# Attention and experts on one core: batch 0 projected in float32 from unsplit weights, splits of weights moved behind it

## The chip, the cores and the metric

One core of a Trainium2 chip runs the whole program. The metric is the device time of one execution in microseconds. Engines: PE (TensorE: matrix products and transposes), DVE (VectorE), ACT (ScalarE), POOL (GpSimd) and SP (SyncE, which here only issues loads and stores).

## The reference

Eight batches of 128 tokens and 128 context rows, width 256. All is float32. Cut to what matters:

```python
q = rms_norm(layernorm(x) @ Wq.T, q_norm_w)      # 16 heads of 128
kv_in = concat([ctx, layernorm(x)])              # 256 rows of keys and values
k = rms_norm(kv_in @ Wk.T, k_norm_w)             # 4 heads of 128
v = kv_in @ Wv.T
q, k = rope(q, item_pos), rope(k, [pos, item_pos])
x = x + softmax(q k^T / sqrt(128)) v @ Wo.T      # each key head serves 4 query heads
x = x + ffn(layernorm(x))                        # top 2 of 8 experts, 16 wide each
```

## The kernel before

**Split products.** PE takes float32 operands reduced (float32r) in one pass. To keep precision, each operand is split into a high part (an ACT copy to float32r) and a low part (original minus high part, on DVE or POOL), and a product is three passes: low x high, high x low, high x high (`three`, L944 to L946). A projection of 128 rows to 512 columns has two halves of the inner dimension, so six passes. Weights are ten chunks of 128x1024: Wk, Wv, four of Wq (one for each key head's four query heads), four of Wo. Each is loaded once (512 KB, `load_w`, L287) into one of five buffers `w_raw`, and split once: `split_w` of ACT (high part, L507, by the copy at L505), then `split_w` of DVE (low part, L667, by L665) or `w_lo_pool` (L375).

**Slots.** The work goes in 32 groups, one for each batch and key head, g = 4b + s. Each engine runs a hand-written list `slot(g, n)` for each group, in a fixed order; engines meet only at semaphores. In slot n PE does: scores of group n; queries of group n+1; values of group n-1 (attention output); one projection of the next batch (`kv_unit`: context keys, token keys, context values, token values for s = 0 to 3); flips (transposes) of the first pair of probabilities; flips of the queries of n+1; output projection of n-1; flips of the second pair of probabilities. DVE makes the maxima of scores (L780) and the bias (L787), the products of queries with the rotation tables (L694), scales the first pair's probabilities (L817), and makes low parts (L665). ACT makes exponentials (L614), squares for the norms (L522) and high parts (L505). POOL adds up the rotations (L248, L249), scales the second pair's probabilities (L434), takes inverse roots as a power (L398), normalises keys (`k_norm`, L424) and makes tables (L385). Slots 0 to 8 are written out, the middle is a hardware loop, the tail is written out again.

**Head.** Ahead of slot 0 each engine has its own list for batch 0. SP issues positions, frequencies, tokens, context, Wk, norm weights, then four more weights, in one queue, and later loads each wait for the split that frees their buffer. DVE and POOL build the angles of the rotations in two parts (`first_trig`: 4 tiles of 64 columns, batches 0 and 1; `later_trig`: 12 tiles), with a three-step range reduction (`subtract_turns`, L721) and a clamp (L724); ACT makes sines and cosines (L554 to L560), the first part early, the later part last ahead of slot 0. PE starts with 28 flips (`keep_busy`, which only occupy it), then flips the normalised tokens (`x_flip`), waits for the low part of Wk, projects context keys and token keys, waits for the low part of the first Wq for queries 0, for that of Wv for values of context and tokens, and flips keys and queries. `k_norm` of both key units is on POOL. The other weights are split in the head and in slots 0 to 3: ACT does six high parts in the head and four in slots 0 to 2 (`w_late`); low parts: DVE two in the head, two in slot 0, one in slot 1 (`w_dve`), POOL two in the head and one each in slots 0, 1 and 3 (`w_pool`).

The lists that hand out the splits of the slots (L223 to L225; the key is the slot, the value the chunk and, for low parts, the count of high parts to wait for):

```python
w_late = {0: (wQ + 3, wO + 1), 1: (wO + 2,), 2: (wO + 3,)}
w_dve = {0: (wQ + 2, 5), 1: (wQ + 3, 7)}
w_pool = {0: (wO + 1, 8), 1: (wO + 2, 9), 3: (wO + 3, 10)}
```

## Time and profile before

| | us |
|---|---|
| median of 3 runs | 345.58 (345.2 to 345.95) |
| the profiled execution's own time | 347.08 |
| its span, first to last instruction | 345.4 |
| PE busy | 317.6 (92%) |
| DVE busy | 291.3 (84%) |
| ACT busy | 242.4 (70%) |
| POOL busy | 231.4 (67%) |

The mean granted clock of TensorE is 0.979 of full speed (full is 2.4 GHz, the lower level 1.2 GHz). The page cuts the span in 40 slices; each digit is the busy share in tenths:

```profile
PE   6559679999999999999999999999999999989895
DVE  4698978789989998989899998999898989787722
ACT  3549867877876778877767777678768877666501
POOL 5678999878885877667784788478857774444100
PEclk9689998999999999999999999999999999999999
DMA  4930130000100010001000100001000100010000
```

### The profile page before, as it was taken

What the parts mean: (1) busy time and instruction counts of PE and PEld (TensorE: products, weight loads), DVE (VectorE), ACT (ScalarE), POOL (GpSimd) and SP (SyncE); (2) the same over time, 40 slices, a digit from 0 to 9 for tenths busy, and PEclk for the clock granted to TensorE, in tenths of its full rate; (3) what the DMA queues carried; (4) which work ended last, traced back from release to release, by engine and by line L of the source; (5) the groups of instructions that cost most, each with busy time, mean ns of one, the idle gap of its engine ahead of it and who ended that gap; (6) DMA issues with size and microseconds to landing.
All of it is one profiled execution on the core that took longest, in us unless ns stands there. A gap on an engine that the chain in (4) does not pass through costs nothing.

```text
span 345.4 us, 6774 instructions
## 1 busy us (share of the span) xinstructions
PE 317.6 (92%) x2012; PEld 276.9 (80%) x2012; DVE 291.3 (84%) x616; ACT 242.4 (70%) x876; POOL 231.4 (67%) x344
## 2 busy tenths in 40 slices
PE   6559679999999999999999999999999999989895
PEld 5337568888988888888878888888888888777785
DVE  4698978789989998989899998999898989787722
ACT  3549867877876778877767777678768877666501
POOL 5678999878885877667784788478857774444100
PEclk9689998999999999999999999999999999999999
DMA  4930130000100010001000100001000100010000
GB/s 148 328 113 14 60 106 0 2 1 15 32 3 0 18 47 0 3 15 48 0 2 1 45 16 0 0 15 46 0 0 1 33 0 2 0 31 3 0 15 17
DMA packets 6794, 10.19 MB, mean 30 GB/s; under 512 B 1008, under 2 KB 5488, under 8 KB 6768
## 3 DMA queue, kind: packets, MB, share of 16 engines
q1 hardware_dynamic: 6768, 9.88, 9.0%
q8 instruction: 12, 0.20, 0.2%
q14 instruction: 14, 0.11, 0.1%
HBM read 8.83 MB, written 1.05 MB: 29 GB/s over the span
## 4 chain that ended last, share of the span: by engine, by line
PE 63%; DVE 13%; ACT 7%; issue 6%; POOL 4%; DVEq 0%; ACTq 0%; POOLq 0%
PE ps_tr L949 8%; PE ps_pT L949 6%; PE ps_o L944 4%; PE ps_o L946 4%; PE ps_o L945 4%; PE ps_s L944 3%; PE ps_s L946 3%; PE ps_s L945 3%; PE ps_q L944 3%; PE ps_q L946 3%; PE ps_q L945 3%; DVE qprod L694 3%; PE ps_pT L946 3%; PE ps_pT L945 3%; PE ps_pT L944 3%
## 5 line engine op out<-in xcount | busy, mean ns | idle before, releaser
L614 ACT ACTIVATE probs<-ps_s,sbias,qscale 128x256 f32<-128x256 f32 x128 | 70.9, 562 | 38.6 <-DVE sbias L787 38.5
L248 POOL TENSOR_TENSOR qrot<-qprod 128x256 f32<-128x256 f32 x31 | 22.9, 737 | 42.4 <-DVE qprod L694 42.3
L665 DVE TENSOR_TENSOR pT_lo<-ps_pT,pT_hi 128x512 fp32r<-128x512 f32 x64 | 43.6, 686 | 5.8 <-ACT pT_hi L505 5.3
L505 ACT ACTIVATE pT_hi<-ps_pT 128x512 fp32r<-128x512 f32 x64 | 38.1, 595 | 9.7 <-PE ps_pT L949 9.1
L949 PE MATMUL ps_pT<-ident,probs 128*128 128x128 f32 x256 | 39.3, 276 | 4.3 <-DVE probs L817 3.0
L434 POOL TENSOR_TENSOR probs<-probs,rsums_pool 128x512 f32<-128x512 f32 x32 | 33.9, 1059 | 12.2 <-DVE rsums_pool L898 12.0
L694 DVE TENSOR_TENSOR qprod<-ps_q,q_tab 128x1024 f32<-128x1024 f32 x32 | 39.0, 1220 | 2.8 <-PE ps_q L946 1.4
L780 DVE TENSOR_REDUCE ps_o<-ps_s 128x2 f32<-128x512 f32 x64 | 41.3, 691 | 0.0
L944 PE MATMUL ps_s<-kT_lo,qT_hi 128*128 128x256 f32 x128 | 38.9, 304 | 0.9 <-DVE qT_lo L665 0.9
L949 PEld LDWEIGHTS ps_pT<-ident,probs 128*128 128x128 f32 x256 | 30.6, 141 | 11.1 <-DVE probs L817 4.9
L944 PE MATMUL ps_o<-w_lo,aT_hi 128*128 128x256 f32 x128 | 39.4, 308 | 0.1
L946 PE MATMUL ps_o<-w_hi,aT_hi 128*128 128x256 f32 x128 | 36.5, 285 | 0.0
L945 PE MATMUL ps_o<-w_hi,aT_lo 128*128 128x256 f32 x128 | 36.3, 284 | 0.0
L946 PE MATMUL ps_s<-kT_hi,qT_hi 128*128 128x256 f32 x128 | 36.2, 283 | 0.0
L945 PE MATMUL ps_s<-kT_hi,qT_lo 128*128 128x256 f32 x128 | 36.1, 282 | 0.0
L398 POOL TENSOR_TENSOR qscale<-qve,neg_half 128x4 f32<-128x4 f32 x32 | 34.3, 1073 | 2.5
L522 ACT ACTIVATE ps_q<-ps_q 128x128 f32<-128x128 f32 x128 | 35.3, 279 | 0.0
L665 DVE TENSOR_TENSOR qT_lo<-ps_tr,qT_hi 128x512 fp32r<-128x512 f32 x31 | 21.4, 690 | 15.6 <-ACT qT_hi L505 15.2
L944 PE MATMUL ps_q<-w_lo,xT_hi 128*128 128x512 f32 x64 | 26.2, 409 | 1.9 <-POOL w_lo L375 1.7
L944 PEld LDWEIGHTS ps_o<-w_lo,aT_hi 128*128 128x128 f32 x128 | 24.4, 191 | 2.7 <-DVE aT_lo L665 1.8
L614 ACT ACTIVATION_READ_ACCUMULATOR probs<-ps_s,sbias,qscale 128x1 f32 x128 | 25.6, 200 | 0.0
L944 PEld LDWEIGHTS ps_s<-kT_lo,qT_hi 128*128 128x128 f32 x128 | 24.5, 191 | 1.4 <-issue 1.0
(168 smaller groups left out, 1004.4 us busy)
## 6 DMA issues: line engine op xcount, KB each, us to landing
w_raw<-in_weights SPq DMA_DIRECT2D x10, 512.0 KB, 4.4
x_ln<-in_x SPq DMA_DIRECT2D x8, 128.0 KB, 2.0
ctx_raw<-in_ctxT SPq DMA_DIRECT2D x8, 128.0 KB, 2.3
x_res<-in_x SPq DMA_DIRECT2D x8, 128.0 KB, 2.1
out<-later_tokens SPq DMA_DIRECT2D x8, 128.0 KB, 1.9
ffn_in_w<-in_experts_in SPq DMA_DIRECT2D x1, 136.0 KB, 8.4
...
```

What stands on the lines that cost most here:

```text
L398: g_.tensor_tensor(dst, var, neg_half[:, 0:cols], ALU.pow).then_inc(done, step)
L434: g_.tensor_tensor(probs[:, 2:4, :], probs[:, 2:4, :], rsums_pool[:, :].unsqueeze(2).to_broadcast([P, 2, KEYS]), ALU.mult).then_inc(s_pn_p ...
L505: return a_.activation(dst, src, ACT.Copy)
L522: ins = a_.activation(head, head, ACT.Square, accum_out=ss[:, h:h + 1])
L614: ins = a_.activation(probs[:, h, :], ps_s[h // 2][:, (h % 2) * KEYS:(h % 2 + 1) * KEYS], ACT.Exp, bias=sbias[:, h:h + 1], scale=qscale[:, ...
L665: return v_.tensor_tensor(dst, src, hi.bitcast(F32), ALU.subtract)
L694: return v_.tensor_tensor(out[:, :, :, :], src, by, ALU.mult)
L780: v_.tensor_reduce(smax[:, 2 * t:2 * t + 2], ps_s[t][:, :].rearrange("p (h n) -> p h n", h=2), AX.X, ALU.max, negate=True).then_inc(s_max[ ...
L944: t_.matmul(out, l_hi, r_lo, start=first, stop=False)
L945: t_.matmul(out, l_lo, r_hi, start=False, stop=False)
L946: return t_.matmul(out, l_hi, r_hi, start=False, stop=last)
L949: return t_.matmul(out, src, ident[:, :], is_transpose=True, start=True, stop=True)
```

## The change

Batch 0's eight projections (context keys, context values, token keys, token values, queries 0 to 3) multiply in float32 straight from the loaded weights, tokens and context (`project_whole`, two matmuls each). Neither the first tokens nor the first context are split. The weights are still split for the batches behind: Wk, Wv and Wo's first chunk get their high parts in the head, the other seven in slots 1 to 4. The four Wq chunks are loaded a second time for that. Buffers are now given out by two tables (whole and split use). The first context and Wk are loaded from ACT's queue. `first_trig` covers 2 tiles (batch 0), `later_trig` 14; DVE takes over the range reduction of the later part, and ACT makes its sines and cosines in the middle of the head. Batch 0's key normalisation goes from POOL to ACT (`k_norm`, four scaled copies); token keys have their own small tiles (`first_x`). PE's start-up flips are 24, and three groups of 8 stand between the flips of keys and queries. In DVE's slots the second low part of probabilities comes ahead of the weight's low part, not behind it. Cut to its core:

```diff
-        w_late = {0: (wQ + 3, wO + 1), 1: (wO + 2,), 2: (wO + 3,)}
-        w_dve = {0: (wQ + 2, 5), 1: (wQ + 3, 7)}
-        w_pool = {0: (wO + 1, 8), 1: (wO + 2, 9), 3: (wO + 3, 10)}
-        first_trig, later_trig = slice(0, 4 * HALF), slice(4 * HALF, 2 * B * HALF)
+        whole_home = {wK: 0, wQ: 1, wV: 2, wQ + 1: 3, wQ + 2: 4, wQ + 3: 3}
+        split_home = {wK: 0, wV: 2, wO: 1, wO + 1: 0, wQ + 1: 1, wO + 2: 2, wQ: 4, wO + 3: 0, wQ + 2: 3, wQ + 3: 4}
+        w_late = {1: (wO + 1, wQ + 1), 2: (wQ, wO + 2), 3: (wO + 3, wQ + 2), 4: (wQ + 3,)}
+        w_dve = {1: (wO + 1, 4), 2: (wQ, 6), 3: (wO + 3, 8)}
+        w_pool = {0: (wV, 2), 1: (wQ + 1, 5), 2: (wO + 2, 7), 3: (wQ + 2, 9), 4: (wQ + 3, 10)}
+        q_split_by = {3: (s_wlo_dve, 4), 4: (s_wlo_pool, 2), 5: (s_wlo_pool, 4), 6: (s_wlo_pool, 5)}
+        o_split_by = {1: (s_wlo_dve, 2), 2: (s_wlo_dve, 3), 3: (s_wlo_pool, 3), 4: (s_wlo_dve, 5)}
+        first_trig, later_trig = slice(0, 2 * HALF), slice(2 * HALF, 2 * B * HALF)
...
 @@ SP
-            load_ctx(slice(0, P))
-            load_w(w_order[0])
-            for c in w_order[1:RAW]:
-                load_w(c)
+            for c in (wV, wQ, wQ + 1, wQ + 2):
+                load_w(sp, c, whole_home[c])
...
+            sp.wait_ge(s_kvps, 2)
+            load_ctx(sp, slice(P, 2 * P))
+            sp.wait_ge(s_qps, 1)
+            load_w(sp, wO, split_home[wO])
...
 @@ POOL, head
-            w_lo_pool(wQ, 2)
             k_rms(2)
-            k_norm(2)
-            k_rms(4)
-            pool.wait_ge(s_kTps, 2)
-            k_norm(4)
+            k_rms(4, *first_x)
             q_scale(0)
             ln1(KV)
-            w_lo_pool(wQ + 1, 4)
-            pool.wait_ge(s_kvps, 3)
-            ctx_lo(32, 2 * KV)
+            ctx_lo(32, KV)
+            pool.wait_ge(s_trig, 4)
             k_tables(KV, 1)
 @@ ACT, head
+            def k_norm(u, krs=krs):
+                act.wait_ge(s_kadd, u)
+                act.wait_ge(s_krs, u)
+                for h in range(KV):
+                    ins = a_.activation(krot_n[:, h, :], krot[:, h, :], ACT.Copy, scale=krs[:, h:h + 1])
+                ins.then_inc(s_kn, 2)
...
+            load_ctx(act, slice(0, P))
+            load_w(act, wK, whole_home[wK])
             act.wait_ge(s_const, 4)
             a_.activation(warm[:, 0:1], half_pi[:, :], ACT.Sin)
             sines(first_trig, 1)
             cosines(first_trig, 1)
+            act.wait_ge(s_kvps, 1)
+            squares(ps_kv, kss, s_ksq, 2, krot_n)
+            act.wait_ge(s_xTps, KV)
+            copy(xT_whole[:, :, :].rearrange("p t n -> p (t n)"), ps_tr[:, 0:D]).then_inc(s_xTwhole, 1)
+            split_w(wK)
+            act.wait_ge(s_kvps, 3)
+            squares(ps_s[0], first_x[0], s_ksq, 2, krot_n)
             split_w(wV)
+            act.wait_ge(s_qps, 1)
+            squares(ps_q, qss, s_qsq, 1, qrot)
             sines(later_trig, 2)
             cosines(later_trig, 2)
             a_.activation(warm[:, 1:2], half_pi[:, :], ACT.Exp)
+            act.wait_ge(s_ksq, 4)
+            k_norm(2)
+            copy(v_hi[0][:, 0, :], ps_pT[0][:, :]).then_inc(s_vhi, 2)
+            copy(v_hi[0][:, 1, :], ps_pT[1][:, :]).then_inc(s_vhi, 2)
+            k_high(2, 0, 0)
+            k_norm(4, first_x[2])
+            ctx_hi(32)
+            k_high(4, 0, 1, ps_o)
+            split_w(wO)
+            q_high(0, ps_s[1])
 @@ DVE, head, from the later range reduction on
+            for part in TWO_PI:
+                subtract_turns(later_trig, part)
+            clamp(later_trig)
+            dve.wait_ge(s_ksq, 2)
+            products(ps_kv, k_tab[0][:, 0], kprod).then_inc(s_kprod, 2)
             rotate(v_, krot, kcos, ksin).then_inc(s_kadd, 2)
+            products(ps_s[0], k_tab[0][:, 1], kprod).then_inc(s_kprod, 2)
             ln1(KV)
             dve.wait_ge(s_kprod, 4)
             dve.wait_ge(s_kn, 2)
             rotate(v_, krot, kcos, ksin).then_inc(s_kadd, 2)
             q_products(0, 0)
             ln1_moments(KV)
             rotate(v_, qrot, qcos, qsin).then_inc(s_qrot, 1)
             k_low(2, 0, 0)
+            v_low(0, 0, 0, ps_pT[0])
+            v_low(0, 0, 1, ps_pT[1])
+            split_w(wK, 1)
             k_low(4, 0, 1, ps_o)
+            q_low(0, ps_s[1])
 @@ DVE, slot
                 if n == 0:
-                    split_w(wO, 6)
+                    split_w(wO, 3)
...
+                if n < GROUPS:
+                    p_low(g, 1)
                 if n in w_dve:
                     split_w(*w_dve[n])
-                if n < GROUPS:
-                    p_low(g, 1)
 @@ PE
+            def project_whole(ps, lT, c):
+                for t in range(DT):
+                    ins = t_.matmul(ps[:, :], lT[:, t, :], whole(c)[:, t * GRP:(t + 1) * GRP],
+                                    start=t == 0, stop=t == DT - 1)
+                return ins
...
-            keep_busy(28, ps_tr)
+            keep_busy(24, ps_tr)
+            pe.wait_ge(s_w[wK], 16)
+            project_whole(ps_kv, ctx_raw, wK).then_inc(s_kvps, 1)
+            pe.wait_ge(s_w[wV], 16)
+            project_whole(ps_pT[0], ctx_raw, wV).then_inc(s_kvps, 1)
             x_flip(0)
+            project_whole(ps_s[0], xT_whole, wK).then_inc(s_kvps, 1)
+            queries_whole(0)
+            project_whole(ps_pT[1], xT_whole, wV).then_inc(s_kvps, 1)
+            keep_busy(8, ps_tr)
             k_flip(2)
+            keep_busy(8, ps_o)
             k_flip(4, ps_o)
+            keep_busy(8, ps_s[1])
+            q_flip(0, ps_s[1])
...
+                    if n in q_split_by:
+                        pe.wait_ge(*q_split_by[n])
+                    if n + 1 < KV:
+                        queries_whole(n + 1)
+                    else:
+                        queries(g + 1, p if s < 3 else 1 - p, (s + 1) % KV)
```

SP's other new loads, in order: Wo's second chunk and the last Wq chunk (whole), then, behind the loads of slot 0's step, the second loads of Wq's chunks and Wo's last two, each behind the low part or the queries that free its buffer. The semaphore counts of the context's and the tokens' splits (`s_chi`, `s_clo`, `s_xThi`, `s_xTlo`) start one batch later.

## Rows read from the trace of the kernel before

**Rows 1.** Windows table: busy time (and instructions) of each engine, TensorE clock, DMA share, GB/s

```profile
0.00:12.29 12.29, 5.28 (x28) 5.07 (x28) 6.42 (x13) 4.19 (x7) 5.75 (x19) 0.90 0.64 229
12.29:31.92 19.63, 14.59 (x60) 11.10 (x61) 16.67 (x22) 13.00 (x39) 15.47 (x20) 0.80 0.38 120
31.92:41.18 9.26, 6.80 (x38) 5.10 (x39) 8.54 (x15) 8.32 (x30) 8.49 (x11) 1.00 0.18 58
41.18:53.42 12.24, 10.05 (x56) 8.66 (x56) 10.01 (x17) 8.55 (x31) 11.85 (x14) 0.89 0.24 76
53.42:63.17 9.75, 9.60 (x61) 8.28 (x59) 7.76 (x17) 7.74 (x24) 8.15 (x9) 0.96 0.00 0
63.17:72.17 9.00, 9.00 (x58) 7.91 (x59) 7.10 (x14) 7.50 (x23) 7.99 (x15) 1.00 0.01 2
72.17:80.71 8.54, 8.54 (x59) 7.70 (x58) 8.19 (x16) 6.54 (x27) 6.95 (x8) 1.00 0.06 16
80.71:89.11 8.40, 8.40 (x57) 7.46 (x56) 7.45 (x17) 6.65 (x30) 6.62 (x10) 1.00 0.11 33
```

**Rows 2.** Timeline, PE, head: start us, length us, line, operation [idle before <-releaser]

```profile
12.29 0.69 PE L949 MATMUL ps_tr<-ident,xn 128*128 128x128 f32 x2 [4.76 <-DVE xn L682]
```

**Rows 3.** DMA issues at 3.62: the first weight behind Wk, us to landing last

```profile
w_raw<-in_weights SPq DMA_DIRECT2D x1, 512.0 KB, 6.2
```

**Rows 4.** Timelines of PE, DVE and POOL, slots 2, 4 and 5

```profile
59.92 0.60 PE L949 MATMUL ps_pT<-ident,probs 128*128 128x128 f32 x4
...
58.37 0.69 DVE L817 TENSOR_TENSOR probs<-probs,ps_o 128x512 f32<-128x512 f32 x1
...
78.28 0.60 PE L949 MATMUL ps_tr<-ident,qrot 128*128 128x128 f32 x4
...
77.29 0.74 POOL L249 TENSOR_TENSOR qrot<-qprod 128x256 f32<-128x256 f32 x1
...
86.86 0.63 PE L949 MATMUL ps_tr<-ident,qrot 128*128 128x128 f32 x4
...
85.28 0.74 POOL L248 TENSOR_TENSOR qrot<-qprod 128x256 f32<-128x256 f32 x1 [0.78 <-DVE qprod L694]
85.98 0.74 POOL L249 TENSOR_TENSOR qrot<-qprod 128x256 f32<-128x256 f32 x1
```

**Rows 5.** Timeline, PE: two split passes, then a float32 product and what follows it

```profile
34.29 0.39 PE L944 MATMUL ps_q<-w_lo,xT_hi 128*128 128x512 f32 x1
34.52 0.40 PE L945 MATMUL ps_q<-w_hi,xT_lo 128*128 128x512 f32 x1
...
116.71 0.59 PE L1033 MATMUL ps_q<-up_w,agT 128*128 128x256 f32 x2
117.14 0.60 PE L949 MATMUL ps_pT<-ident,probs 128*128 128x128 f32 x4
```

**Rows 6.** Groups of instructions by form, ACT, 0 to 35 us

```profile
L505 ACT ACTIVATE w_hi<-w_raw 128x1024 fp32r<-128x1024 f32 x6 | 6.1, 1048 | 0.8 <-DMA w_raw<-in_weights 0.8
...
L598 ACT ACT_TABLE_LOAD x1 | 1.3, 1283 | 0.0
...
L554 ACT ACTIVATE sin_t<-probs 128x768 f32<-128x768 f32 x1 | 0.9, 861 | 0.0
...
L505 ACT ACTIVATE kT_hi<-ps_o 128x512 fp32r<-128x512 f32 x1 | 0.6, 603 | 0.0
```

**Rows 7.** Groups of instructions by form, DVE, 0 to 35 us

```profile
L721 DVE SCALAR_TENSOR_TENSOR probs<-later_tokens,probs 128x768 f32<-128x768 f32 x3 | 2.9, 950 | 0.0
```

**Rows 8.** Timelines of DVE, POOL and PE, slots 0 and 1

```profile
41.45 1.55 DVE L665 TENSOR_TENSOR w_lo<-w_raw,w_hi 128x1024 fp32r<-128x1024 f32 x1
...
41.88 1.72 POOL L249 TENSOR_TENSOR krot<-kprod 128x256 f32<-128x256 f32 x1
...
46.09 2.39 POOL L375 TENSOR_TENSOR w_lo<-w_raw,w_hi 128x1024 fp32r<-128x1024 f32 x1
...
49.98 0.63 PE L949 MATMUL ps_tr<-ident,qrot 128*128 128x128 f32 x4 [1.99 <-POOL qrot L249]
```

195 lines of the change are left out of this document (89 added, 106 removed).

## The prediction

> **What bounds the kernel now.** I first read the windows table, cut where PE's first stop ends and then at the starts of the scores of groups 0 to 6 [rows 1]. The head, up to the scores of group 0, takes 31.92 us, with PE busy for 5.28 + 14.59. Slots 0 and 1 take 9.26 and 12.24, slots 2 and 3 take 9.75 and 9.00, slots 4 and 5 take 8.54 and 8.40. In slots 3 to 5 PE is busy all the time: there the kernel is bound by TensorE, and whatever is lost before them goes straight to the end. In slot 1 POOL is the fullest engine (11.85 of 12.24).
>
> In PE's timeline of the head [rows 2] the reader is to see a stop of 4.76 us, until DVE has made the normalised tokens at 12.2. No projection runs before it ends. The weights are there earlier: a load issued at 3.62 landed 6.2 later, at 9.8 [rows 3]. That is the time the change can win, since a projection in float32 waits for no split.
>
> Then I looked how tightly the early slots are packed, by pairs of a PE row and the row that it needs [rows 4]. In slot 2 the flips of the first probabilities start at 59.92, and DVE had them ready at 58.37 + 0.69 = 59.06: slack 0.86. In slot 4 the flips of the queries start at 78.28, and POOL had rotated them at 77.29 + 0.74 = 78.03: 0.25. In slot 5 it is 86.86 against 86.72: 0.14, and POOL had idled 0.78 before its two rotations.
>
> **The price of a float32 projection.** The 128x256 float32 product with the experts' weights makes two records, and the next instruction starts 0.43 us after the first (116.71 to 117.14); a 128x512 split pass is followed after 0.23 [rows 5]. A projection is now six such passes, 1.4 us. In float32 it is two matmuls of twice those columns, 4 x 0.43 = 1.72, so 0.32 more. The Trainium skill (FP8 and Floating Point Precision, TensorE Precision Notes) says that true FP32 takes four passes through the array; against three split products that would be an estimate of 4/3 of 1.4, 1.87 us, and the trace comes out a little below it. Eight projections change: five in the head, where the price stands in the chain below, and queries 1 to 3 in slots 0 to 2. There each costs 0.32 where PE sets the pace; in slot 0 it doesn't (busy 6.80 of 9.26 [rows 1]).
>
> **The head, engine by engine.**
> PE: 24 start-up flips instead of 28 (5.28 us [rows 1]) end near 7.0, and the context's keys follow at once, to 8.8, if Wk is there; its load now goes out first on ACT's queue, over 1 us earlier. Wv goes out fifth on SP's queue, near 2.7; with the 6.2 of rows 3 it lands at 8.9, and the row's own landing was 9.8. I take 9.8. Context values then end at 11.5, token flips and ACT's copy at 12.4 (DVE does half the columns of the first angles and has the tokens ready near 10.2), then keys, queries 0 and values at 1.72 each: queries 0 are done near 16.0, values near 17.7.
>
> ACT becomes the late engine. It squares queries 0 up to 17.5 and then makes the later sines and cosines: three passes over 14 tiles where there were 12, each 0.86 x 14/12 = 1.0, and the table load of 1.28 [rows 6], 21.9. Only then comes the scaling of the context's keys, which POOL did before: four small pieces, some 1.1 in all, 23.1. Behind it wait two copies of values, kT_hi, the second scaling, the context's high part, kT_hi, one weight split of 1.05, and qT_hi; at 0.5 to 0.6 a copy [rows 6] the last ends near 28.6.
>
> DVE now has the whole range reduction ahead of the keys: three passes of 0.95 x 14/12 = 1.1 [rows 7] and smaller ones end near 15.0, two key products near 18.3. Then it waits for ACT's first scaling, 23.1, because the next rotation overwrites what that reads. Behind that wait stand, at 0.6 to 0.69 for 512 columns [rows 4] and twice that for 1024: the rotation, products and rotation of queries 0, kT_lo, two v_lo, the low part of Wk, kT_lo and qT_lo, 7.0 us: 30.1. PE waits for the last, so the scores start at 30.2.
>
> POOL has less here: it waits for DVE's second token statistics (near 25.2), then does the context's low part and batch 1's tables, to 28.6, ahead of its first work in slot 0. SP waits only for things long over (context values 11.5, queries 0 16.0); its four extra loads of 512 KB come in slots 0 to 3, where DMA is nearly idle (share 0.00 to 0.24 [rows 1]), and the next batches' rows behind them aren't needed before slot 7. Both at nothing; a load that came late would show as ACT waiting for it.
>
> Head: **-1.7**. Bounds: 0, if the landing or a pause of PE eats it; -2.7, if DVE's wait fills.
>
> **Slots 0 and 1.** Slot 0 keeps its chain on POOL: rotation and scaling for the slot, rotation, scale and normalisation of keys, a weight's low part (2.39, now Wv's), and only then the rotation for group 2, for which PE waits 1.99 [rows 8]. DVE no longer splits a second weight there, 1.55 us under which POOL's rotation of keys took 1.72 where such a pass takes 0.74 [rows 4, 8]: -1.0. With that wait in it, slot 1 has a mean clock of 0.89 [rows 1], a loss of 1.35 over 12.24; with a shorter wait I expect most of it back, -1.1. Together **-2.1**. Bounds: 0 and -3.
>
> **Slots 2 to 5, where the splits went.** Slots 1 to 3 now each end on ACT with two high parts, and on DVE with a low part that waits for the first of them and stands ahead of the next slot's maxima. POOL gets a low part in slots 0 to 4.
> - Slot 2: between the last copy of probabilities and its maxima lie a high part (1.05) and a low part (1.2 to 1.4), with the 0.6 pass beside the first: 1.8 late. Less the slack of 0.86, plus 0.32 for queries 3: +1.25.
> - Slot 3: PE needs the low part of Wq for queries 4 right after the scores (its new wait for s_wlo_dve 4). From the last flips on: copy 0.6, high part 1.05, low part 1.3; the scores cover 1.4 of these 2.95: +1.5.
> - Slot 4: the maxima are 1.8 late again, against a slack that I take as 0.55, between those of rows 4. POOL's low part also stands behind the context's, which waits for both high parts and its own on ACT; the rotation for group 5 comes about 0.35 later still: +1.6.
> - Slot 5: POOL's low part at the end of slot 4, 2.39, has the idle 0.78 and the slack 0.14 to hide in: +1.5.
> In sum **+5.85**. Bounds: +1.0, the float32 prices alone, all splits hidden; +8, if POOL and DVE also slow each other as in slot 0. After slot 5 nothing differs.
>
> **Sum:** -1.7 - 2.1 + 5.85 = +2.05 on the profiled execution's span of 345.36. That execution took 347.08 with what lies around it, and the median of the runs is 345.58, so 1.5 less; I put the sum on the median: 347.6.
>
> **Rivals.**
> *Splits hidden.* For it: ACT has 1.5 to 2 us idle in each of slots 2 to 5, DVE 1 to 2 [rows 1]. Against it: the slacks of 0.14 to 0.86, and that these engines work in a fixed order. It gives 345.6 - 1.7 - 2.1 + 1.0 = 342.8, and decides for faster once slots 2 to 5 lose less than 3.8 in sum. Chance 0.25, for all from 341.8 to 344.9.
> *Two thirds of the splits' price.* 345.6 - 3.8 + 3.9 = 345.7. Chance 0.15.
> *Low clock into slot 0.* Between 17.7 and 30.2 PE would have nothing but short flips. In the head of before, the mean clock after the stop of 4.76 us was 0.80 [rows 1, 2]. At the lower level the scores (1.4) and a float32 projection (1.72) take twice as long; about half of that would fall in it, +1.6: 349.2. A late Wv, so that the float32 projections gain nothing, costs as much. The Trainium skill (TensorE: Matmul & The Clock Gate, Why this matters for your kernels) asks that there be no long idle gaps between bursts of matmuls, which speaks for this case. Chance 0.18.
> *The forecast.* 347.6, own range 346.3 to 349.0. Chance 0.42.
>
> A difference under 0.2% (0.7 us) can't be told from none here. Faster is the first rival and a little of the second, 0.27; same the rest of the second, 0.10; slower 0.63. The range reaches from inside the first rival to above the third, with about a tenth left out on each side: 342.4 to 350.3.
>
> **What would show it.** Scores of group 0 near 30.2, with ACT's first scaling of keys near 22 and DVE waiting some 4 us for it; scores of group 2 near 49.6; PE waiting over 1 us for DVE's w_lo after the scores of slot 3, and about 1.5 for POOL's qrot in slot 5; scores of group 6 near 91.2 against 89.11. The forecast is wrong if slots 2 to 5 show no waits of PE, or if the first scores start before 29 or after 32.

## The result and the profile after

| | before | after |
|---|---|---|
| median, us | 345.39 (345.17 to 345.95, 4 runs) | 352.04 (351.53 to 352.52, 4 runs) |
| ratio | | 1.0187, 95% interval 1.017 to 1.0204 |
| span of the profiled execution | 345.4 | 349.8 |

The changed kernel is 1.9% slower, 6.65 us. One of its rows of slices, to be laid beside that of before: PE has nines from slice 12 on (96 us), where it had them from slice 7 on, and eights in slices 6 to 11.

```profile
PE   6848788888899999999999999999999999989896
```

The windows table of after, cut as that of before [rows 1], at the same 12.29 and then at the starts of the scores of groups 0 to 6. The columns are the stretch and its length, busy time (and instructions) of PE, its weight loads, DVE, ACT and POOL, the granted clock, the DMA share and GB/s.

```profile
0.00:12.29 12.29, 7.86 (x32) 5.52 (x33) 5.16 (x13) 2.89 (x10) 4.96 (x18) 1.00 0.64 236
12.29:31.47 19.18, 12.59 (x51) 8.44 (x50) 14.88 (x22) 15.53 (x44) 13.44 (x20) 0.82 0.22 73
31.47:40.87 9.40, 6.94 (x37) 4.66 (x37) 7.54 (x13) 5.95 (x27) 4.60 (x5) 1.00 0.37 135
40.87:50.95 10.08, 8.84 (x55) 7.08 (x53) 7.79 (x15) 6.14 (x26) 9.69 (x13) 1.00 0.43 149
50.95:61.74 10.79, 9.76 (x59) 7.42 (x58) 8.80 (x18) 8.87 (x29) 8.46 (x10) 1.00 0.31 106
61.74:73.36 11.62, 9.23 (x61) 7.93 (x60) 8.13 (x15) 8.55 (x24) 11.28 (x16) 1.00 0.15 47
73.36:83.59 10.23, 8.99 (x59) 7.58 (x58) 9.70 (x17) 8.49 (x30) 6.90 (x8) 1.00 0.04 14
83.59:93.41 9.82, 8.51 (x58) 7.44 (x56) 7.81 (x19) 7.61 (x31) 9.29 (x13) 1.00 0.09 28
```

| stage | before [rows 1] | after | difference | predicted |
|---|---|---|---|---|
| head | 31.92 | 31.47 | -0.45 | -1.7 |
| slots 0 and 1 | 21.50 | 19.48 | -2.02 | -2.1 |
| slot 2 | 9.75 | 10.79 | +1.04 | +1.25 |
| slot 3 | 9.00 | 11.62 | +2.62 | +1.5 |
| slot 4 | 8.54 | 10.23 | +1.69 | +1.6 |
| slot 5 | 8.40 | 9.82 | +1.42 | +1.5 |
| sum | 89.11 | 93.41 | +4.30 | +2.05 |

After slot 5 the two run alike (256.3 and 256.4 us to the end). So the gain of slots 0 and 1 came as worked out, and so did the price of slots 2, 4 and 5; the head gained less than forecast, and slot 3 cost more. The rows behind that, from PE's timeline of after (start, duration, and in brackets the idle time before and what ended it):

```profile
10.62 1.98 PE L1007 MATMUL ps_pT<-w_raw,ctx_raw 128*128 128x512 f32 x4 [1.06 <-DMA w_raw<-in_weights]
...
15.12 1.88 PE L1007 MATMUL ps_q<-w_raw,x2T 128*128 128x512 f32 x4
16.84 1.88 PE L1007 MATMUL ps_pT<-w_raw,x2T 128*128 128x512 f32 x4
...
23.99 1.11 PE L987 MATMUL ps_tr<-ident,krot_n 128*128 128x128 f32 x4 [4.41 <-ACT krot_n L545]
24.90 1.91 PE L987 MATMUL ps_o<-ident 128*128 128x128 f32 x8
...
29.37 0.60 PE L987 MATMUL ps_s<-ident,qrot 128*128 128x128 f32 x4
31.47 0.36 PE L982 MATMUL ps_s<-kT_lo,qT_hi 128*128 128x256 f32 x1 [1.50 <-DVE qT_lo L693]
...
48.72 0.63 PE L987 MATMUL ps_tr<-ident,qrot 128*128 128x128 f32 x4 [1.24 <-POOL qrot L252]
...
58.22 0.66 PE L987 MATMUL ps_pT<-ident,probs 128*128 128x128 f32 x4 [0.66 <-DVE probs L855]
...
64.89 0.50 PE L982 MATMUL ps_q<-w_lo,xT_hi 128*128 128x512 f32 x1 [1.49 <-DVE w_lo L693]
...
71.13 0.63 PE L987 MATMUL ps_tr<-ident,qrot 128*128 128x128 f32 x4 [0.91 <-POOL qrot L252]
...
79.94 0.66 PE L987 MATMUL ps_pT<-ident,probs 128*128 128x128 f32 x4 [0.72 <-DVE probs L855]
...
91.18 0.63 PE L987 MATMUL ps_tr<-ident,qrot 128*128 128x128 f32 x4 [1.31 <-POOL qrot L252]
```

Slot 1 (48.72): the wait for POOL's rotation is 1.24, where it was 1.99 [rows 8], and no low clock follows it; the table has 1.00. Slot 2 (58.22): the maxima and with them the probabilities come late. Slot 3 has two waits: 1.49 for the low part of Wq (64.89), as forecast, and another 0.91 for POOL's rotation (71.13), which was not. POOL's timeline shows what stands ahead of that rotation:

```profile
67.20 2.42 POOL L396 TENSOR_TENSOR w_lo<-w_raw,w_hi 128x1024 fp32r<-128x1024 f32 x1
```

In slot 4 the first probabilities are late by 0.72 (79.94) and POOL's rotation by 0.52, in slot 5 POOL's rotation by 1.31. The granted clock is 1.00 in all slots, so no wait there is followed by a low clock.

In the head, the values of the context wait until 10.62 for Wv, and three float32 projections then take 1.82, 1.72 (15.12 to 16.84) and 1.71, start to start. The timelines of DVE and of ACT show what comes between them and the scores:

```profile
6.68 0.18 DVE L756 CAST pos_f<-pos_i 128x16 f32<-128x16 int32 x1 [6.68 <-DMA freq<-in_frequencies]
...
24.04 0.42 DVE L251 TENSOR_TENSOR krot<-kprod 128x256 f32<-128x256 f32 x1 [3.52 <-ACT krot_n L545]
...
30.63 0.69 DVE L693 TENSOR_TENSOR qT_lo<-ps_s,qT_hi 128x512 fp32r<-128x512 f32 x1 [0.37 <-ACT qT_hi L519]
```

```profile
18.35 1.00 ACT L576 ACTIVATE sin_t<-probs 128x896 f32<-128x896 f32 x1
...
22.68 1.26 ACT L545 ACTIVATE krot_n<-krot,krs 128x128 f32<-128x128 f32 x4
...
30.00 0.60 ACT L519 ACTIVATE qT_hi<-ps_s 128x512 fp32r<-128x512 f32 x1 [0.23 <-PE ps_s L987]
```

ACT's late sines, the table load (1.28 from 21.28) and the scaling of the keys (22.68) stand as forecast ahead of DVE's rotation, which waited 3.52 for them, and all of it is about 0.9 later than in the prediction.

The head has a low clock of its own, behind PE's stop of 4.41:

```profile
24.00:28.00 4.00, 3.80 (x17) 0.50 0.00 0
```

The columns are us, PE's busy time, its granted clock, the DMA share and GB/s. Eight idle flips take 1.91 there (24.90); the eight at 18.55, at the full clock, take 1.04. The next eight stand ahead of the flips of the queries (29.37), ACT's qT_hi waits 0.23 for those (30.00), and DVE's last low part 0.37 for qT_hi (30.63).

### The profile page after: what moved, and what is told of

Read it like the earlier page. It is cut to its first block, busy times and chain, and to the rows that moved or that the text cites. A ratio compares the mean times of both kernels' runs of the same rounds, so it can differ in the third digit from the quotient of the medians.

```text
span 349.8 us, 6764 instructions
## 1 busy us (share of the span) xinstructions
PE 318.4 (91%) x2000; PEld 271.0 (77%) x2000; DVE 288.3 (82%) x616; ACT 244.0 (70%) x883; POOL 228.2 (65%) x340
## 3 DMA queue, kind: packets, MB, share of 16 engines
HBM read 10.93 MB, written 1.05 MB: 34 GB/s over the span
## 4 chain that ended last, share of the span: by engine, by line
PE 57%; DVE 12%; POOL 10%; ACT 10%; issue 7%; DMA 2%; SPq 0%; POOLq 0%; DVEq 0%; ACTq 0%
PE ps_tr L987 9%; PE ps_pT L987 6%; PE ps_o L982 4%; PE ps_o L984 3%; PE ps_o L983 3%; DVE qprod L722 3%; POOL w_lo L396 3%; PE ps_s L982 3%; PE ps_s L984 3%; PE ps_s L983 3%; PE ps_q L983 2%; PE ps_q L984 2%; PE ps_q L982 2%; PE ps_pT L984 2%; DMA w_raw<-in_weights 2%
## 5 line engine op out<-in xcount | busy, mean ns | idle before, releaser
L984 PE MATMUL ps_o<-w_hi,aT_hi 128*128 128x256 f32 x128 | 35.8, 279 | 0.0
L536 ACT ACTIVATE ps_q<-ps_q 128x128 f32<-128x128 f32 x124 | 34.2, 280 | 0.0
L987 PE MATMUL ps_tr<-ident,qrot 128*128 128x128 f32 x124 | 19.6, 281 | 7.5 <-POOL qrot L252 4.0
L982 PE MATMUL ps_pT<-pT_lo,v_hi 128*128 128x512 f32 x64 | 26.2, 409 | 0.0
```

The costliest lines, as they stand in the source:

```text
L536: ins = a_.activation(head if out is None else out[:, h, :], head, ACT.Square, accum_out=ss[:, h:h + 1])
L982: t_.matmul(out, l_hi, r_lo, start=first, stop=False)
L984: return t_.matmul(out, l_hi, r_hi, start=False, stop=last)
L987: return t_.matmul(out, src, ident[:, :], is_transpose=True, start=True, stop=True)
```

## The experiments

Slot lengths in us, each from one profiled execution of a kernel (start of the scores of a group to those of the next); medians and ratios from all executions, the ratio against the kernel before on the same chip.

| kernel | median (runs) | ratio, interval | head | slots 0, 1 | slots 2, 3, 4, 5 |
|---|---|---|---|---|---|
| e1 before again | 345.77 (10) | 1.0000, 0.9982 to 1.0018 | 30.72 | 9.27, 12.61 | 9.39, 9.01, 8.60, 8.39 |
| after | 352.04 (4) | 1.0187, 1.0170 to 1.0204 | 31.47 | 9.40, 10.08 | 10.79, 11.62, 10.23, 9.82 |
| e2 | 351.73 (4) | 1.0175, 1.0151 to 1.0199 | 31.13 | 9.38, 10.24 | 10.78, 11.59, 10.24, 9.83 |
| e3 | 348.94 (6) | 1.0090, 1.0061 to 1.0120 | 27.21 | 10.82, 10.08 | 10.81, 11.60, 10.22, 9.83 |
| e4 | 349.69 (4) | 1.0120, 1.0086 to 1.0154 | 30.85 | 9.38, 8.66 | 10.79, 11.60, 10.24, 9.80 |
| e5 | 355.32 (4) | not comparable | 43.13 | 9.41, 8.65 | 9.70, 9.01, 8.57, 8.41 |
| e6 | 349.05 (1) | | 31.14 | 9.39, 10.07 | 9.74, 10.58, 10.29, 9.76 |
| e7 | 347.61 (1) | | 31.22 | 9.39, 8.65 | 10.80, 10.71, 9.75, 8.62 |
| e8 | 348.08 (10) | 1.0053, 1.0025 to 1.0081 | 28.27 | 12.25, 10.29 | 10.78, 11.60, 10.23, 9.81 |
| e9 | 347.91 (8) | 1.0058, 1.0029 to 1.0087 | 27.39 | 11.09, 10.25 | 11.15, 9.81, 11.22, 9.06 |
| e10 | 345.36 (12) | 0.9994, 0.9968 to 1.0020 | 27.43 | 9.40, 10.25 | 11.15, 9.81, 12.20, 8.92 |
| e11 | 348.10 (12) | 1.0062, 1.0039 to 1.0084 | 27.62 | 9.40, 10.29 | 10.80, 12.52, 10.17, 10.17 |
| e12 | 346.87 (12) | 1.0027, 1.0009 to 1.0044 | 27.43 | 9.40, 8.66 | 10.80, 12.95, 10.16, 10.18 |
| e13 | 344.90 (12) | 0.9971, 0.9956 to 0.9987 | 27.43 | 9.40, 8.65 | 11.16, 9.81, 12.79, 8.34 |
| e14 | 345.24 (12) | 0.9974, 0.9956 to 0.9993 | 27.36 | 9.41, 9.32 | 9.93, 13.10, 9.00, 9.83 |
| e15 | 342.75 (6) | 0.9896, 0.9875 to 0.9917 | 28.12 | 9.40, 9.33 | 9.93, 10.05, 8.56, 9.96 |

**e1: the kernel before once more.** No edit. The median moved by 6.65 us and the two profiled spans by only 4.4, so I asked whether the profile that I had worked on was an unusual one.

> The kernel before, unchanged, to see how its executions differ. Measured so far: 6.65 us between the medians, but only 4.4 us between the two profiled spans (345.4 and 349.8). Theory A: the profiled execution of before was a long one, since the granted clock fell in slot 1 (50.7 to 54.1, mean 0.89 over the slot), and most executions of before don't have that; then most spans here are near 343.7 with a mean clock near 0.99, and where a profile shows no low clock in slot 1, slot 1 takes about 11 us instead of 12.24. Rival: time around the span differs between the two kernels; then spans stay at 345.4 and the clock at 0.979.

```profile
39.99:52.60 12.61, 10.42 (x57) 9.03 (x56) 10.15 (x17) 8.55 (x31) 12.22 (x14) 0.86 0.22 74
```

The columns are those of the windows table of after. The low clock of slot 1 is there again (0.86), and slot 1 takes 12.61. So one half of theory A fell: the low clock is not what made the first profile long. The other half held: the ten spans here are 343.1 to 345.1, against 345.4. What the first profile had more is in the head, 31.92 against 30.72, and in slot 2, 9.75 against 9.39; in slot 1 it had 0.37 less. Against this execution, which is a typical one (345.96, median 345.77), the change costs +0.75 in the head, -2.40 in slots 0 and 1, and +1.40, +2.61, +1.63, +1.43 in slots 2 to 5: +5.42.

**e2: the first context and Wk back on SP's queue.**

```diff
-            load_ctx(act, slice(0, P))
-            load_w(act, wK, whole_home[wK])
 @@ SP, behind the first tokens
+            load_ctx(sp, slice(0, P))
+            load_w(sp, wK, whole_home[wK])
```

> The kernel after, with the first context and Wk loaded from SP's queue as before (behind the tokens). Theory A: with those loads on ACT's queue ahead, the frequencies landed at 6.6 instead of 4.6, and the whole angle chain of DVE started 2 us late; that cost part of the head, so the frequencies land near 4.6 again, scores of group 0 start 0.3 to 1 us earlier than 31.47, and the time is 351 to 351.7. Rival: ACT's order (sines, table load, key scaling) sets the start whatever DVE does early; Wk and context values come no earlier, scores stay at 31.5 or later and the time at 352 or above.

```profile
4.25 0.17 DVE L756 CAST pos_f<-pos_i 128x16 f32<-128x16 int32 x1 [4.25 <-DMA freq<-in_frequencies]
```

DVE's first operation waits for the frequencies: 6.68 in the changed kernel, 4.25 here, 4.66 and 4.23 in the kernel before. In e3, e4 and e8 to e15, which have the two loads on ACT's queue, it is 5.75 to 6.64. So these loads hold a small load on SP's queue back by 1.1 to 2.4 us. Yet the scores come only 0.34 earlier, since ACT's order sets their start (the 4.41 before 23.99 stays, 4.40), and in e6 and e7, which keep the loads on ACT's queue, they come as early (31.14 and 31.22). The effect is real, but no part of the loss can be put down to it.

**e3: the later sines, cosines and the table for exponentials behind the head's last copies on ACT.**

```diff
-            sines(later_trig, 2)
-            cosines(later_trig, 2)
-            a_.activation(warm[:, 1:2], half_pi[:, :], ACT.Exp)
             act.wait_ge(s_ksq, 4)
             k_norm(2)
...
             q_high(0, ps_s[1])
+            sines(later_trig, 2)
+            cosines(later_trig, 2)
+            a_.activation(warm[:, 1:2], half_pi[:, :], ACT.Exp)
```

> The kernel after, with the later sines and cosines and the load of the Exp table moved to the end of ACT's head, as in the kernel before. Theory A: they hold back the key scaling by 4.3 us, for which DVE waits 3.5 us; without them DVE sets the pace, scores of group 0 start near 28.7, and the exponentials of group 0 near 31.3 to 32 instead of 34.0; time 349 to 350 (2 to 3 us less). Rival: the exponentials then wait for the sines and the table at the new place, and slot 0 gives back what the head won: scores start early but slot 1 starts at 40.9 as in the kernel after, time 352.

The scores start at 27.21, 4.26 us earlier, and 1.5 earlier than expected. Part of that is the clock: the eight idle flips ahead of the queries' flips take 0.87 here, start to start, in place of 1.45. Slot 0 gives 1.42 back. PE now meets its idle stretch (1.57 busy in 24 to 28) right ahead of the scores and runs them, and the float32 projection behind them, at a low clock:

```profile
24.00:28.00 4.00, 1.57 (x12) 0.87 0.26 86
28.00:32.00 4.00, 4.00 (x15) 0.71 0.12 47
```

(Columns as for the changed kernel's head above.)

Against e1's head the changed one could have won 3.5 us, 2.1 after what slot 0 gives back; ACT's order spent it. That slot 0 gives back time by the clock, and not because the exponentials now stand behind sines and table, is shown by e10, which has the same order on ACT in the head and a slot 0 of 9.40.

**e4: two low parts into the head's idle time.** DVE's for Wk ahead of its wait for the keys' scaling, POOL's for Wv from slot 0 into the head.

```diff
             ln1(KV)
+            split_w(wK, 1)
             dve.wait_ge(s_kprod, 4)
...
-            split_w(wK, 1)
             k_low(4, 0, 1, ps_o)
...
-        w_pool = {0: (wV, 2), 1: (wQ + 1, 5),
+        w_pool = {1: (wQ + 1, 5),
 @@ POOL, head
             q_scale(0)
+            w_lo_pool(wV, 2)
             ln1(KV)
```

> The kernel after, with two low parts moved into idle time of the head: Wk's on DVE ahead of its 3.5 us wait, Wv's on POOL ahead of its 4.2 us wait (it was at the end of slot 0). Theory A: scores of group 0 start 1.1 us earlier (about 30.4), and in slot 1 PE no longer waits for the rotation of group 2 (1.24 us), so slot 1 is 1 us shorter; time 350 (2 us less). Rival: qT_hi on ACT (30.6) and not DVE's queue is the last thing before the scores, so the head wins 0.3 at most, and the slots' later waits swallow the rest: over 351.3.

Slot 1 falls by 1.42 to 8.66, and PE's wait for the rotation of group 2 is gone. The whole of a POOL pass of 2.41 us in slot 0 had cost 1.4. In the head the rival held: the scores come 0.62 earlier, but Wv had landed 0.37 earlier in this execution (10.25), so that the moved pass of DVE won some 0.25. Its last low part now waits 0.76 for ACT's qT_hi, where it waited 0.37.

**e5, e6, e7: the splits of the slots cut to 8 columns**, all of them (but for Wo's first low part, in slot 0), DVE's alone, POOL's alone. The batches behind the first then compute with wrong weights. The diff is that of POOL; ACT's and DVE's are of the same kind, and the halves not written are filled with zeros by DVE at its start.

```diff
-                    w_lo_pool(*w_pool[n])
+                    w_lo_pool(*w_pool[n], 8)
...
-            def w_lo_pool(c, n):
+            def w_lo_pool(c, n, cols=CH):
                 pool.wait_ge(s_whi, n)
+                if cols < CH:
+                    pool.wait_ge(s_fill, 1)
```

> The kernel after, with every split of weights in slots 0 to 4 cut to 8 of 1024 columns on all three engines (except Wo's first low part on DVE), the rest of these tiles filled with zeros by DVE while it waits for the first loads; batches 1 to 7 compute with wrong weights. Slots 1 to 5 take 10.08, 10.79, 11.62, 10.23, 9.82 in the kernel after, 52.5 in sum. Theory A (the splits in the slots make the loss): slot 1 falls to about 9, slots 2 to 5 to about 9.3, 9.0, 8.6, 8.4, some 44.5 in sum, and no wait of PE over 0.5 us is left in slots 2 to 5. Rival B (the float32 queries, the second loads of weights, or the new order of low parts cost as well): the sum stays over 47. The head may come out later, by the fills; only slot lengths are compared.

```profile
61.19:70.89 9.70, 9.62 (x60) 7.53 (x58) 7.75 (x18) 7.32 (x30) 6.25 (x10) 1.00 0.33 108
70.89:79.90 9.01, 9.01 (x58) 7.93 (x59) 7.18 (x15) 6.86 (x24) 8.14 (x16) 1.00 0.19 60
```

The columns are those of the windows table above. The fills delay the head by 12 us, which is all that the median of 355.32 says. The four slots take 35.69 in place of 42.46, and PE is busy all but throughout (slots 4 and 5 are full as well): 6.77 of the price is the splits', and what is left over the 35.39 of e1, 0.3, is all in slot 2 (9.70 against 9.39), where the float32 projection of queries 3 stands. Of the 1.43 in slot 1, all is POOL's pass of slot 0, as e4 found.

> As the kernel after, with only DVE's three low parts in slots 1 to 3 cut to 8 columns (rest filled with zeros early). Theory A: they alone make the maxima of slots 2 to 4 late and hold PE at the start of slot 3; slots 2, 3, 4 go from 10.79, 11.62, 10.23 to about 9.7, 10.4, 9.5, because POOL's low parts then set slots 3 to 5; slot 5 stays near 9.8. Sum of slots 1 to 5 near 49.5. Rival: ACT's two high parts in each slot end, not DVE's one low part, make the delay; then slots 2 to 4 shrink by less than 0.4 each.

> As the kernel after, with only POOL's five low parts in slots 0 to 4 cut to 8 columns (rest filled with zeros early). Theory A: slot 1 shrinks by 1.2 (wait for the rotation of group 2), slot 2 hardly, slot 3 by 1 to 1.5 (wait for POOL's rotation 0.91, and POOL no longer slowed), slot 4 by 0.5, slot 5 by 1.4: sum of slots 1 to 5 near 48. Rival: POOL's waits are made by the late maxima and products of DVE; then slots 3 and 4 keep their length.

Without DVE's, slots 2 and 3 fall by 1.05 and 1.04, slot 4 not at all: POOL's rotation is then what PE waits for (1.53). Without POOL's, slots 1, 3, 4 and 5 fall by 1.43, 0.91, 0.48 and 1.20, and the 1.47 for Wq's low part in slot 3 stays. In slots 2 to 5 the two save 2.09 + 2.58 = 4.67 when taken away one at a time, and all three together 6.77. The 2.10 between the two are ACT's own share, or what the passes cover of each other; in slot 4, where one at a time they save 0.42 and together 1.66, it is most. ACT's alone was not tried. e6 and e7 were executed once each.

**e8: the edits of e3 and e4 together**, but for Wk's low part, which goes behind the low part of queries 0 on DVE.

```diff
             v_low(0, 0, 1, ps_pT[1])
-            split_w(wK, 1)
             k_low(4, 0, 1, ps_o)
             q_low(0, ps_s[1])
+            split_w(wK, 1)
```

> The kernel after, with the later sines at the end of ACT's head, Wk's low part behind qT_lo on DVE, and Wv's low part on POOL in the head. If the gains of the two earlier runs add up (3.1 for the sines, 1.4 of the 2.35 for POOL's part, 0.3 to 1 for DVE's order): 346.5 to 347.5, scores of group 0 near 26.2. Rival: with the scores earlier, the exponentials wait for sines and table on ACT, and only the earlier 3.1 + 1.4 or less is seen: 347.5 or more.

```profile
28.00:32.00 4.00, 3.73 (x14) 0.50 0.41 123
32.00:36.00 4.00, 3.91 (x10) 0.71 0.16 33
...
40.00:44.00 4.00, 3.67 (x16) 0.64 0.77 262
```

The gains of e3 and e4 did not add up: the median is only 0.9 under e3's. The executions now lie between 346.48 and 351.33, and this profile is of the longest: the scores start 3.2 earlier than in the changed kernel, and the low clock, 0.50 and 0.71 over eight us, makes slot 0 12.25 long. The 0.64 stands in slot 1, which takes 10.29 where e4's took 8.66, though PE's wait for the rotation is gone here too.

**e9: e8 with the first two quarters of Wq exchanged** (the first to POOL, the second to DVE), DVE's low parts ahead of the low part of the queries and one slot later, and the context's high part ahead of the weights' on ACT.

```diff
-        w_late = {1: (wO + 1, wQ + 1), 2: (wQ, wO + 2),
+        w_late = {1: (wO + 1, wQ), 2: (wQ + 1, wO + 2),
-        w_dve = {1: (wO + 1, 4), 2: (wQ, 6), 3: (wO + 3, 8)}
+        w_dve = {2: (wO + 1, 4), 3: (wQ + 1, 6), 4: (wO + 3, 8)}
-        w_pool = {1: (wQ + 1, 5),
+        w_pool = {1: (wQ, 5),
...
+                if n in w_dve:
+                    split_w(*w_dve[n])
                 if n + 1 < GROUPS:
                     q_low(g + 1)
```

> e8's kernel with the splits of the slots put elsewhere: Wq's low part from DVE (end of slot 2) to POOL (end of slot 1), Wq's second chunk in its place; DVE's three low parts one slot later, ahead of qT_lo, where DVE waits 0.6 to 2 us anyway, and no longer ahead of the maxima; ACT's context split ahead of its weights in slot 3. Theory A: maxima no longer late, and PE doesn't wait for Wq's low part in slot 3 (1.48): slots 2, 3, 4, 5 go from 10.8, 11.6, 10.2, 9.8 to about 9.9, 10.2, 9.5, 9.8, so 3 us less than e8: near 345. Rival: POOL's low parts (2.4 each) hold the rotations in every one of these slots, as in the run without DVE's splits (9.74, 10.58, 10.29, 9.76): 2.1 us less, near 346.

```profile
58.02 0.39 PE L983 MATMUL ps_o<-w_lo,aT_hi 128*128 128x256 f32 x1 [1.63 <-DVE w_lo L694]
...
78.82 0.39 PE L983 MATMUL ps_o<-w_lo,aT_hi 128*128 128x256 f32 x1 [1.42 <-DVE w_lo L694]
```

Slot 3 falls by 1.8 and slot 5 by 0.8, slots 2 and 4 rise by 0.4 and 1.0: the waits for the queries' weights became waits for the output's. Slots 2 to 5 take 41.24 in place of 42.42 in the profiles, but the median stays where e8's was; the gain that I expected did not come.

**e10: e9 with 16 idle transposes ahead of the scores of group 0.**

```diff
             q_flip(0, ps_s[1])
+            pe.wait_ge(s_kTlo, 2)
+            keep_busy(16, ps_tr)
```

> e9's kernel with 16 more flips on PE between the flips of queries 0 and the scores of group 0, where PE otherwise has nothing to do for 2.4 us. In e8's profile the granted clock was 0.50 from 28 to 32 us and 0.71 to 36, slot 0 took 10.83 instead of 9.40, and executions spread from 346.5 to 351.3. Theory A: the low clock in slots 0 and 1 makes that; with the flips the clock stays up, slot 0 takes 9.4 to 9.9, slot 1 near 8.7, the spread falls under 2 us and the median is 1 to 2 us under e9's. Rival: slot 0 is long because ACT's exponentials come behind sines and table; then the length stays over 10.5 and the medians agree within 0.5.

```profile
36.00:40.00 4.00, 3.37 (x15) 0.65 0.81 282
```

and later, in slot 4:

```profile
76.00:80.00 4.00, 2.82 (x17) 0.77 0.03 9
```

Slot 0 runs at the full clock and takes 9.40, and the median falls by 2.55. (The 10.83 of the expectation is not e8's slot 0, which took 12.25; e3's took 10.82 and e9's 11.09.) The low clock in slot 1 stays (10.25 in both; e9 had 0.87 and 0.70 there), and slot 4 has one that e9 had not, behind two waits of 0.79 and 1.42. The spread did not fall.

**e11 and e12.** e11 puts two of DVE's low parts back at the end of slots 1 and 3; e12 is e11 with twelve idle transposes in slot 0.

```diff
 @@ e11
-        w_dve = {2: (wO + 1, 4), 3: (wQ + 1, 6), 4: (wO + 3, 8)}
+        w_dve = {1: (wO + 1, 4), 3: (wO + 3, 8)}
+        w_dve_early = {3: (wQ + 1, 6)}
...
 @@ e12, PE, behind the flips of the second probabilities
+                if n == 0:
+                    keep_busy(12, ps_o)
                 if s == 0 and nxt:
                     pe.wait_ge(s_qTlo, g + 2)
                     x_flip(g + KV)
```

> The kernel of e10_clock_kept with two of VectorE's three late low parts put back at the end of their slots (the output's second and fourth quarter, in slots 1 and 3); the queries' second quarter keeps its early place in slot 3. In e9 and e10 TensorE waited 1.6 us (slot 2) and 1.4 us (slot 4) for VectorE's low parts of the output weights. Theory A (those two waits are the rest of the price, and a low part finished one slot earlier removes them): slot 2 falls from 11.15 to about 10.2 (the low part of a slot 1 end still delays the maxima by about 1.2), slot 4 from 11.2 to about 10.0, slot 3 rises from 9.8 to about 10.6, slot 5 stays at 8.9; together -1.5 us, a median near 343.9, ratio about 0.994 against the kernel before. Theory B (POOL's passes set the length of slots 2 to 5 whatever VectorE's order is): the four slots together stay at 41.1 within 0.4 and the median at 345.4.

```profile
62.57 2.39 POOL L397 TENSOR_TENSOR w_lo<-w_raw,w_hi 128x1024 fp32r<-128x1024 f32 x1
64.92 0.71 POOL L252 TENSOR_TENSOR qrot<-qprod 128x256 f32<-128x256 f32 x1
65.61 1.70 POOL L253 TENSOR_TENSOR qrot<-qprod 128x256 f32<-128x256 f32 x1
```

DVE's and PE's timelines of the same time:

```profile
65.11 1.61 DVE L695 TENSOR_TENSOR w_lo<-w_raw,w_hi 128x1024 fp32r<-128x1024 f32 x1
```

```profile
67.45 0.63 PE L991 MATMUL ps_tr<-ident,qrot 128*128 128x128 f32 x4 [2.57 <-POOL qrot L253]
```

The two waits for the output's weights are gone, but slot 3 takes 12.52 where I expected 10.6, and slot 5 10.17 where I expected 8.9. The reader is to see POOL: its low part (2.39) stands ahead of the rotation for the next group, and the second half of that rotation takes 1.70 in place of the 0.71 of the first, beside DVE's low part (65.11 to 66.72). PE waits 2.57, and the clock falls to 0.57 in the four us behind it. The four slots take 43.66, where theory A had some 39.7 and theory B 41.1: both fell, and the median is 2.7 above e10's.

> e11 with twelve more idle transposes of TensorE in slot 0, ahead of the transposes of batch 1's tokens, where e10's trace shows TensorE idle for 1.31 us (36.63) and then a granted clock of 0.65 at 36 to 40 us and 0.92 at 40 to 44, in slot 1. Theory A (the low clock of slot 1 follows that idle stretch of slot 0): granted clock 1.00 in slot 1, slot 1 falls from 10.25 to about 9.0 and the median lies 1 us under e11's. Theory B (the low clock follows the sum of the short waits of slot 0, of which this is one): the clock still falls in slot 1 and the median is e11's within 0.4.

```profile
36.00:40.00 4.00, 4.00 (x25) 1.00 0.75 195
```

The clock of slot 1 follows the idle stretch of slot 0: with it filled, slot 1 takes 8.66 in place of 10.29, and the median falls by 1.23.

**e13 and e14.** e13 is e10 with those twelve transposes. e14 is e13 with the output's second and fourth quarter and the queries' second split one slot earlier.

```diff
 @@ e14
-        w_late = {1: (wO + 1, wQ), 2: (wQ + 1, wO + 2), 3: (wO + 3, wQ + 2),
+        w_late = {0: (wO + 1,), 1: (wQ + 1, wQ), 2: (wO + 2, wO + 3), 3: (wQ + 2,),
-        w_dve = {2: (wO + 1, 4), 3: (wQ + 1, 6), 4: (wO + 3, 8)}
+        w_dve = {1: (wO + 1, 4), 2: (wQ + 1, 5), 3: (wO + 3, 8)}
```

> The kernel of e10_clock_kept with the twelve idle transposes that e12 added in slot 0. Theory A (the two effects are independent: e12 gained 1.6 us in its profile and 1.2 in the median over e11 by the clock of slot 1, and the order of e10 is better than that of e11 by 1.8 to 2.7): granted clock 1.00 in slot 1, slot 1 at 8.7, median near 344.1, ratio about 0.995 and a narrower spread than e10's 4.2 us. Theory B (e10's low median came from executions that had the clock anyway, so there is nothing to add): median 345.4, as e10.

> e13 with ScalarE's high parts of the output's second quarter moved from slot 1 to slot 0, of the queries' second from 2 to 1, of the output's fourth from 3 to 2, and VectorE's low parts, one in each of slots 1, 2 and 3, ahead of the low part of the queries; POOL's four stay in slots 1 to 4. Theory A (what is left of the price in slots 2 to 5 is that low parts end after their reader is due): TensorE's waits of 1.6 us in slot 2 and 1.4 in slot 4 for VectorE's low parts are gone, slot 2 falls from 11.15 to about 10, slot 4 from 11.2 to about 10, slot 1 rises by at most 0.7; median near 342.5, ratio about 0.99. Theory B (POOL's low part stands ahead of the queries' rotation on POOL and slows beside VectorE's, whatever is due when; in e11 the rotation took 1.70 in place of 0.72 beside such a pass and TensorE waited 2.57 us): TensorE's waits for POOL's rotation grow to 1.5 us or more in slots 2 and 3, and the median stays within 0.5 of e13's.

e13 is the first version whose whole interval lies under the kernel before; 344.9 came where 344.1 was expected, and slot 4 again met a low clock (0.60 in 76 to 80). Its executions lie within 1.9 us, e10's within 4.2. e14 has something of both its expectations: slots 2 and 4 fall to 9.93 and 9.00 as theory A said, and PE waits 2.95 for the rotation as theory B said, though in slot 3 alone, followed by a clock of 0.83 and 0.74. In sum nothing.

```profile
65.74 0.63 PE L988 MATMUL ps_tr<-ident,qrot 128*128 128x128 f32 x4 [2.95 <-POOL qrot L252]
```

**e15: e14 with POOL's low part of slot 2 gone.** DVE makes one more (the first quarter of Wq in slot 2, the second at that slot's end), POOL one less.

```diff
-        w_late = {0: (wO + 1,), 1: (wQ + 1, wQ), 2: (wO + 2, wO + 3),
-        w_dve = {1: (wO + 1, 4), 2: (wQ + 1, 5), 3: (wO + 3, 8)}
-        w_pool = {1: (wQ, 6), 2: (wO + 2, 7), 3: (wQ + 2, 9), 4: (wQ + 3, 10)}
+        w_late = {0: (wO + 1,), 1: (wO + 2, wQ), 2: (wQ + 1, wO + 3),
+        w_dve = {1: (wO + 1, 4), 2: (wQ, 6), 3: (wO + 3, 8)}
+        w_dve_end = {2: (wQ + 1, 7)}
+        w_pool = {1: (wO + 2, 5), 3: (wQ + 2, 9), 4: (wQ + 3, 10)}
```

> e14 with POOL's low part of slot 2 gone (POOL makes three: the output's third quarter in slot 1, the queries' third and fourth in slots 3 and 4) and VectorE making one more (the queries' first quarter ahead of the low part of the queries in slot 2, their second at the end of slot 2). e14's slot 3 took 13.10 us, with TensorE waiting 2.95 for the rotation that stood behind POOL's low part (2.39) and itself took 1.70 beside VectorE's. Theory A (that order on POOL is what sets slot 3): slot 3 falls to about 10.8 (the maxima 1.2 late behind VectorE's pass at the end of slot 2), the other slots as e14, TensorE's wait for the rotation in slot 3 gone; span 341.5, median near 343.0, ratio about 0.991. Theory B (any 2.4 us of pass in slots 2 and 3 costs the same, whichever engine makes it): slot 3 stays above 12.5 or slot 2 grows by as much, median within 0.5 of e14's.

```profile
64.30 0.66 PE L991 MATMUL ps_tr<-ident,qrot 128*128 128x128 f32 x4 [0.57 <-DVE kT_lo L695]
...
83.12 0.63 PE L991 MATMUL ps_tr<-ident,qrot 128*128 128x128 f32 x4 [1.46 <-POOL qrot L253]
```

and POOL's timeline of slot 3:

```profile
62.59 0.74 POOL L252 TENSOR_TENSOR qrot<-qprod 128x256 f32<-128x256 f32 x1
```

PE's longest wait in slots 1 to 4 is 0.57 (64.30; the scores of groups 2 and 3 wait 0.43 and 0.35), and slot 5 still has 1.46 for POOL's rotation (83.12). POOL's rotation in slot 3 has no low part ahead of it. Slot 3 takes 10.05, against 13.10, and the granted clock is 1.00 throughout. The median is 342.75, 1.0% under the kernel before (interval 0.9875 to 0.9917), with executions within 1.3 us of each other.

## Why the prediction was wrong

The direction, slower, was the likeliest, and most of the mechanism held; the time, 347.6, was 4.4 us too low, and 352.04 lies outside the range. Two terms of the sum were too small, the head and slot 3, and the base was wrong.

- **Slots 0 and 1, -2.1: held** (-2.02), and by both of its terms. PE has the rotation for group 2 at 7.85 us of slot 1 (48.72) in place of 8.80 (49.98 [rows 8]): 0.95, forecast 1.0. From there to the next scores it takes 2.23 in place of 3.44, with no low clock: 1.21, forecast 1.1.
- **Slots 2, 4 and 5, +1.25, +1.6, +1.5: held** (+1.04, +1.69, +1.42), by the waits that were named. (Slot 2 was long in the profile of before; against e1 it is +1.40.) After slot 5, nothing: held.
- **Slot 3, +1.5: the first of the two failing steps.** It measured +2.62. The forecast wait for Wq's low part is there (1.49). The sum took it for the only one of the slot. But POOL has a full slot there (11.28 busy of 11.62), with its low part, 2.42 from 67.20, ahead of the rotation for group 4, and PE waits 0.91 more. e7 shows it: without POOL's passes slot 3 is 0.91 shorter, and the 1.47 stays. POOL's pass of slot 2 was in my list and in no term of the sum.
- **The head, -1.7: the second failing step, and the larger.** It measured -0.45, and +0.75 against a typical execution (e1). The chain was the right one: e3 takes ACT's sines out of it and the scores start 4.26 earlier. Its size was off by two terms. The first is the landing of Wv: 10.6, which is 7.9 after its issue at 2.68, later than both values that I weighed (8.9 and 9.8). The token keys start at 13.30 and not at 12.4, ACT's sines at 18.35 and not at 17.5, and DVE's rotation at 24.04 and not at 23.1: 0.9. The second is a wait that the sum put at nothing. Behind that rotation the last low part ends at 31.32 (30.63 + 0.69), 7.3 later, where I had 7.0, and 0.37 of it is DVE's wait for ACT's qT_hi; PE starts 0.15 behind it: 0.35 in all. Of those 0.37, 0.23 is ACT's own wait for flips that stand behind idle flips at a low clock (0.50 in 24 to 28).
- **The base.** The stages hold 2.25 of the 4.4 us (+4.30 against +2.05). Another 1.5 is this: the profiled execution of before was longer than its median by 1.5, and I put the sum on the median as it stood. Against e1 the excess is in the very stages that the change rewrites: 1.20 in the head and 0.36 in slot 2, less 0.37 in slot 1. My time for the head was added up from starts and lengths and not from the length of the old head, so the excess in the old head may not be taken off: placed on the profiled 347.08, the same sum gives 349.1. Of the rest, 0.34 is that the profiled execution of after (351.70) lies under its median, and 0.3 is behind slot 5 and around the span.
- **The float32 price, 0.32 each: held** in the one place where PE sets the pace. e5 leaves 0.3 over e1, all of it in slot 2. A projection takes 1.72 in the head (15.12 to 16.84), as summed. The Trainium skill (FP8 and Floating Point Precision, TensorE Precision Notes) counts four passes for true FP32; by the estimate that the prediction made of that it would have been 1.87, and the trace stays below it.
- **The rivals.** Splits hidden: refuted by e5, which finds 6.77 us of price in slots 2 to 5. A late Wv came in part (0.8 behind the 9.8 that I took), and made the first term of the head's miss. Low clock into slot 0: not in the changed kernel, whose slot 0 has 1.00; the low clock came and was over ahead of it, in the head, where it cost no more than DVE's last wait, 0.37. It came into slot 0 in e3, e8 and e9, as soon as the scores moved earlier, and cost 1.4 to 2.9 us of it, in the order of the 1.6 that I gave it. The Trainium skill (TensorE: Matmul & The Clock Gate, Why this matters for your kernels) asks for no long idle gaps between bursts of matmuls. The traces agree: behind the gap of 4.41 in the changed kernel's head the clock is 0.50, and 16 idle transposes in the gap of 2.43 ahead of e9's scores brought 2.55 us (e10 against e9). Twelve in a shorter one of 1.31 still brought 1.23 (e12 against e11).

So the change takes a stop of 4.76 us out of the start and spends it three times: on ACT's order in the head (4.26, e3), on POOL's low part in slot 0, which e4 could move (1.42), and on passes in slots 2 to 5 that stand ahead of what PE waits for. It is not the amount of split work alone that loses: e15 does the same splits with 3.96 us less in slots 2 to 5 than the changed kernel. It is still 3.11 over e1 there, and wins by its head and slot 1. What stays open: how much of e15's gain over e14 is the rotation coming in time and how much the clock that is then kept (0.83 and 0.74 over eight us would be 1.7 us of the 3.05 in slot 3, if PE were busy all that time; an estimate), and ACT's own share of the 6.77.
